# GpSimd without its wait for VectorE's one-hot block, in a fused attention and product-key FFN kernel

**Profile.** How to read it: one execution, slowest core, us unless ns; L and a number is a source line. 1 busy time by engine, 2 the same in 40 slices (tenths; PEclk the granted TensorE clock), 3 DMA queues, 4 the chain that set the end, 5 groups by cost and what they waited for, 6 DMA issues and landing times.

```text
span 776.8 us, 19055 instructions
## 1 busy us (share of the span) xinstructions
PE 615.0 (79%) x5319; PEld 512.6 (66%) x5342; DVE 664.7 (86%) x5536; ACT 542.9 (70%) x982; POOL 335.1 (43%) x470
## 2 busy tenths in 40 slices
PE   4558877987888898898889879878977987774465
PEld 3447765766777687777768767767866776563354
DVE  1300756899999999999999999999999999999971
ACT  4535567776878878887887878779887885744441
POOL 2011213433444544654454464445546444533443
PEclk9756997888988989898898999989997998785675
DMA  7200000000000000000000000000000000000000
GB/s 181 110 0 1 1 1 0 3 1 1 3 5 2 5 6 2 5 5 5 2 5 6 2 5 6 5 2 5 5 4 3 5 6 2 5 5 4 3 5 11
DMA packets 9923, 8.37 MB, mean 11 GB/s; under 512 B 2389, under 2 KB 8762, under 8 KB 9690
## 3 DMA queue, kind: packets, MB, share of 16 engines
q1 hardware_dynamic: 9818, 7.16, 3.4%
HBM read 5.63 MB, written 1.52 MB: 9 GB/s over the span
## 4 chain that ended last, share of the span: by engine, by line
DVE 65%; PE 18%; ACT 8%; issue 6%; POOL 2%; DMA 0%; SPq 0%; POOLq 0%; DVEq 0%; ACTq 0%
DVE ohlo L969 11%; DVE idx L875 8%; DVE idx L870 7%; DVE rest L860 7%; DVE top L855 6%; DVE top L865 5%; DVE clast L950 4%; DVE wh L972 3%; DVE crest L936 3%; PE wide L315 3%; DVE ctop L943 2%; DVE ctop L930 2%; PE wide L332 2%; DVE ohhi L965 1%; PE mid L365 1%
## 5 line engine op out<-in xcount | busy, mean ns | idle before, releaser
L1026 POOL TENSOR_TENSOR qks<-exs,poss 128x1024 f32<-128x1024 f32 x24 | 56.4, 2351 | 183.6 <-DVE wh L972 124.9
L969 DVE TENSOR_SCALAR ohlo<-kt 128x256 bf16<-128x256 bf16 x768 | 107.0, 232 | 0.0
L1056 POOL TENSOR_TENSOR cell<-sv 128x64 f32<-128x64 f32 (+1 forms) x144 | 58.6, 442 | 65.3 <-issue 53.4
L870 DVE FIND_INDEX8 idx<-top,scs 128x8 uint32<-128x64 f32 x384 | 75.6, 218 | 0.0
L875 DVE FIND_INDEX8 idx<-top,rest 128x8 uint32<-128x64 f32 x384 | 75.1, 219 | 0.0
L860 DVE MATCH_REPLACE8 rest<-top,scs 128x64 f32<-128x64 f32 x384 | 74.9, 209 | 0.0
L315 PE MATMUL wide<-hnTs,wqk 128*128 128x128 f32 x384 | 70.0, 360 | 0.7 <-ACT hnTs L577 0.7
L315 PEld LDWEIGHTS wide<-hnTs,wqk 128*128 128x128 f32 x384 | 69.1, 278 | 1.2 <-ACT hnTs L577 1.2
L446 PE MATMUL hist<-wh,ohlo 128*128 128x48 bf16 x1536 | 49.9, 188 | 19.0 <-ACT hs L696 12.3
L446 PEld LDWEIGHTS hist<-wh,ohlo 128*128 128x128 bf16 x1536 | 48.8, 99 | 23.1 <-issue 13.7
L1030 POOL TENSOR_TENSOR ygs<-yns,gam 128x128 f32<-128x128 f32 x24 | 10.9, 455 | 111.5 <-ACT yns L612 111.5
(11 more groups left out here) (176 smaller groups left out, 1878.7 us busy)
## 6 DMA issues: line engine op xcount, KB each, us to landing
hs<-in_xT_dram SPq DMA_DIRECT2D x1, 1536.0 KB
out_dram<-out_sb SPq DMA_DIRECT2D x93, 16.0 KB, 1.5
h_all<-in_txt_dram SPq DMA_DIRECT2D x4, 240.0 KB, 5.0
wqk<-in_wqkT_dram SPq DMA_DIRECT2D x1, 512.0 KB, 3.7
wtok<-in_tok_wT_dram SPq DMA_DIRECT2D x1, 384.0 KB
h_all<-in_txt_dram SPq DMA_DIRECT2D x4, 64.0 KB, 2.1
wv<-in_wvT_dram SPq DMA_DIRECT2D x1, 256.0 KB, 3.7
fwq<-in_ffn_wq_dram SPq DMA_DIRECT2D x1, 256.0 KB
```

The costliest lines, as they stand in the source:

```text
L870: last = V.max_index(idx[:, n, 0:8], top[:, n, 0:8], scs[:, n, :])
L969: V.tensor_scalar(ohlo[:, :, i, :], lo, i - MIDDLE, None, ALU.is_equal)
L1056: last = G.tensor_tensor(c[:, :, first:first + rows * cols].rearrange("p m (a b) -> p m a b", a=rows), lists[:, :, 0, a:a + rows].rearrang ...
```

**Timings so far.**

- median of 3 runs: 782.68 us (779.93 to 786.98)
- the profiled execution: 778.58 us, span 776.8 us
- VectorE busy: 664.7 us (86%)
- TensorE busy: 615.0 us (79%)
- ScalarE busy: 542.9 us (70%)
- GpSimd busy: 335.1 us (43%)
- chain that ended last: VectorE 65%, TensorE 18%, ScalarE 8%, issue 6%, GpSimd 2%
- GpSimd idle before `qk` (L1026): 183.6 us, of which 124.9 until the end of VectorE's products (L972)

**Task.**

```python
h = _L0_tok_ref(x, L0_tok_w, L0_tok_b, 16)
h = jnp.concatenate([h, txt], axis=1)
h = h + _L0_attn_ref(_layernorm(h, axis=-1), ...)
h = h + _L0_ffn_ref(_layernorm(h, axis=-1), ...)

# attention: q = elu(h Wq)+1, k = elu(h Wk)+1, state += v k^T over the steps, out = state q,
# then _layer_norm(h + 0.125 * out @ Wo.T, ln_gamma, ln_beta)

# FFN: 8 heads, 2 x 64 keys, the best 16 of each list, then the best 16 of their 256 sums
s0 = jnp.einsum('bshq,eq->bshe', _l2norm(q0), _l2norm(keys0))
s1 = jnp.einsum('bshq,eq->bshe', _l2norm(q1), _l2norm(keys1))
sc0, ix0 = jax.lax.top_k(s0, K)
sc1, ix1 = jax.lax.top_k(s1, K)
cs = (sc0[..., :, None] + sc1[..., None, :]).reshape(b, s, H, K * K)
ci = (ix0[..., :, None] + ix1[..., None, :]).reshape(b, s, H, K * K)
fs, pos = jax.lax.top_k(cs, K)
fi = jnp.take_along_axis(ci, pos, axis=-1)
w = jax.nn.softmax(fs, axis=-1)
inner = jnp.einsum('bsd,bshkd->bshk', hidden_states, expert_down[fi])
act = jax.nn.gelu(inner, approximate=False)
out = jnp.einsum('bshk,bshko->bso', act * w, expert_up[fi])
```

**Patch.** GpSimd no longer waits, at the head of a turn, for the end of the turn's one-hot block (semaphore `P`). Its other waits stay, as do the work and its order on every engine.

```diff
             def turn(i):
-                if 0 <= i - 385 < TILES:
-                    pool.wait_ge(S["P"], i - 385 + 1)
                 tile(qk, i - 379)
                 tile(gs1, i - 386)
                 tile(gs2, i - 386)
                 tile(shd, i - 382)
                 tile(shm, i - 382)
                 tile(cells, i - 382)
                 tile(gate, i - 386)
                 tile(yg, i - 379)
                 tile(sz, i - 383)
                 tile(em, i - 383)
                 tile(h2, i - 379)
                 tile(wn, i - 383)
```

**Predicted.** The prediction took VectorE to bound the kernel (busy 476.44 of 481.00 us); collisions in the steady turns cost 30 us, the last turns nothing, giving 810 us, range 780 to 828, with 0.67 for slower by over 1%.

**After the run.** The kernel now needs 0.87% more time.

The changed kernel takes 791.34 us (median of 6, 788.95 to 793.45) against 784.71 us of the kernel before (median of 6, 779.93 to 787.04). The ratio is 1.0087, 95% interval 1.0049 to 1.0124: 6.6 us slower.

A forecast was written before the change was run, and what follows sets the result against it.

The forecast's parts named there:

- a place where the forecast expected no loss: Last turns, without GpSimd's addition: GpSimd's histogram sums would run before the one-hot block begins and cost nothing.
- GpSimd's earlier start gives it nothing: Steady turns: GpSimd's wait is idle time of a non-bottleneck engine, so starting sooner removes nothing from the path by itself.
- The term of 0.7 x 18 x 2.35 = 30 us: Steady turns: GpSimd's addition delays VectorE's third product by up to 2.35 us, in 0.7 of about 18 turns.
- The reading behind it: VectorE's small two-operand product takes 160 ns or up to 436 ns, read as VectorE waiting for GpSimd's running instruction.
- the forecast's price for a collision: One-hot block of a steady turn: VectorE, without slack, loses up to 2.35 us, the length of GpSimd's addition.

**Why the forecast of about 30 us slower was four times too large, and right in direction by luck.**

**The outcome.** The forecast was 810 us; the changed kernel took 791.3 against 784.7, 6.6 us slower. The main cause lies in the last six of 24 turns, where GpSimd's histogram sums now get in front of or into VectorE's one-hot block and VectorE loses 6.4 us in three of the blocks. That is a place where the forecast expected no loss. The place from which it took its 30 us lost nothing that could be measured. So the direction came out right by luck.

**What held.** VectorE is the fullest engine of the steady turns (busy for 476.44 of 481 us before, 474.85 after), GpSimd's earlier start gives it nothing, and the two engines do keep each other waiting in the one-hot block.

**What the prediction got wrong first: who waits in the steady turns.** It said that GpSimd's 2.35 us addition of queries and keys would get in between the second and the third product of VectorE's block and hold VectorE, in 0.7 of the turns. It never did: in every profiled execution the three products take 1.88 to 1.90 us in all 24 blocks. The addition arrives when VectorE's back-to-back instructions are already running, and it is the addition that stands still: mostly 3.37 us instead of 2.35. GpSimd has idle time for that (busy for 252.68 of 481 us). With the wait out of the 18 steady turns alone the kernel took 785.3 us against 783.0, a ratio of 1.0028 with an interval that holds 1, and its profiled execution began the first of the last six blocks at 656.21 us, where the kernel before began it at 656.04. The term of 0.7 x 18 x 2.35 = 30 us was therefore about zero.

The reading behind it was a small product of 0.16 us on VectorE that took up to 0.44 us under GpSimd's operations. It showed truly that VectorE can be held, but it was a case in which GpSimd's chain of operations was running when VectorE's single instruction came. It said nothing of the reverse order, which is the one in the steady turns.

**What it got wrong second: the last turns.** It said that GpSimd's histogram sums would run before the block begins and cost nothing. In two of the last six turns they do. In three they start just ahead of the block, or inside it right behind GpSimd's work on the weights, and VectorE loses 2.05, 2.18 and 2.15 us, 6.4 us in sum. In the last the sum comes late and is itself held. From the start of the first of these blocks to the end of the kernel it is 120.8 us with the wait and 126.6 without, so 5.8 us of the measured 6.6 are seen there, and the rest is within the interval of the difference, 3.8 to 9.7 us. With the wait missing only in these last six turns the kernel took 790.9 us, ratio 1.0086, the same as with the wait taken out everywhere (1.0087). This is the main cause.

**Who comes first decides.** The order was also forced: with the two sums put ahead of the addition in every turn they start 0.16 to 0.18 us before 16 of the 18 steady blocks. Then VectorE's first four comparisons take 2.67 us instead of 0.61 in each of these, and the kernel takes 820.6 us. 16 turns at 2.06 us are 33 us, with the 5.8 us of the last six turns 39, and the measured distance to the kernel before is 37.5. In one other block the first sum is recorded only 0.02 us ahead of VectorE, and there it was the sum that was held, 7.90 us instead of 1.27: with so small a lead the recorded start doesn't tell who wins. So the forecast's price for a collision was of the right order, and what it lacked was the order of arrival. By the Trainium skill, page "SBUF — State Buffer", section "Who interferes with whom", VectorE in a two-port mode, or with two SBUF inputs while GpSimd reads SBUF, contends with GpSimd for a shared pair of ports, and issue order decides which of them blocks. The traces agree that either can block the other: VectorE lost 2.06 us over a pair of sums, and GpSimd's held operations lost 0.2 to 6.6 us.

**What a single pair of profiles would have told wrongly.** The two profiled executions are 13.7 us apart (776.8 and 790.5 us), twice the change. Of these, 5.8 us arise in the last six turns and 2.9 us before the first one-hot block (it starts at 165.57 and 168.43 us), where the wait had not yet acted. The steady turns of the slower one were 27.3 us apart, many of the faster one 26.9, which looks like a second cost of the change. It isn't: with the wait kept in the steady turns they were 27.3 us apart too. The kernel before itself took 777.7 to 789.0 us in 25 executions, and that goes with the granted clock of TensorE, a mean of 0.849 of full speed in the two executions of 778.7 us and 0.822 to 0.824 in the six of 786.5 to 789.0. That the clock makes the difference is not shown by this. VectorE's small product, which waits under GpSimd's operations in these turns, doesn't explain it either: in a form that is not held it left the width of the turn at 27.32 us.

**Left open.** Whether the held addition costs anything at all in the steady turns: the interval of 0.9991 to 1.0064 allows up to 5 us, and doesn't need any. Also what sets a turn of 27.3 us: the chain of waits ran through VectorE in the changed kernel, and through TensorE and ScalarE in a turn just as wide with the small product in its other form.

**What to carry to other kernels.**

Before a wait between VectorE and GpSimd is taken away, look for each turn which of the two will be running when the other arrives. A GpSimd operation that comes late into a run of VectorE instructions was held here and cost nothing, as GpSimd had slack; two in a row that started 0.18 us early made the bounding engine wait 2.05 us of their 2.5. Look at fill and drain turns by themselves, since the order there is another than in the steady ones: here three of the last six turns held the loss, and with the wait in those six alone it was gone.

**What the runs showed that was not expected.**

- The run of VectorE instructions without a gap kept GpSimd out of all that was left of it, not of one instruction: a sum of 1.27 us took 7.03 us, over most of the 32 comparisons and all three products. The Trainium skill, page "SBUF — State Buffer", section "Who interferes with whom", says that whoever issues first has the shared pair for the whole instruction; here GpSimd was kept out over more than thirty instructions in a row.
- The reverse is not so. Between two back-to-back GpSimd sums VectorE got an instruction in: of the four first comparisons behind the sums the first took 1.17 us and the third 1.30 us, the second and fourth 0.21 us each, and all four 2.66 us, where they take 0.61 alone.
